# First gather stage of a graph layer: three TensorE pieces of a window move to the head of its next turn, and ScalarE's message rows go ahead of VectorE's own rows

## What was changed

On TensorE the sort's last column, the second batch's two count products and the keys' product of a window no longer stand ahead of the product that closes the next window's sum; they stand at the head of the next turn (`last_places`), behind it. The loop is peeled for that. On VectorE the second batch's positions (`rank_place` 1) go from the end of a turn into the next, behind `qm`, and the second batch's near count goes ahead of the first batch's positions. On ScalarE the copy and the store of the message rows (`us`) come ahead of the next window's transpose copy and the row loads, and VectorE's own rows (`rs`) now wait for that copy. TensorE's next write of `bMM` waits for `rs` too.

```diff
--- before.py
+++ after.py
@@ -973,17 +973,17 @@
                             normalise(v)
                         act.wait_ge(*S["qf"].done(w))
                         act.dma_start(qT_d[bass.ds(w, 1)].rearrange("t p d -> (t p) d"), qf[:]).then_inc(SD["outq"].sem, 16)
+                        act.wait_ge(*S["ur"].done(w))
+                        act.wait_ge(*SD["outU"].before(w))
+                        act.activation(us[:], bMM[:, 0:D], ACT.Copy).then_inc(S["us"].sem, 1)
+                        act.wait_ge(*S["us"].done(w))
+                        act.dma_start(tile_rows(table[1], w), us[:]).then_inc(SD["outU"].sem, 16)
                         if v is not None:
                             turned(v)
                             rank_load(act, R, 0, v, v * RB1)
+                            rank_load(act, R, 1, v, v * RB1 + 1)
                         act.wait_ge(*S["rs"].done(w))
-                        act.wait_ge(*SD["outU"].before(w))
-                        act.activation(us[:], bMM[:, 0:D], ACT.Copy).then_inc(S["us"].sem, 1)
                         act.dma_start(tile_rows(own[1], w), rs[:]).then_inc(SD["outR"].sem, 16)
-                        act.wait_ge(*S["us"].done(w))
-                        act.dma_start(tile_rows(table[1], w), us[:]).then_inc(SD["outU"].sem, 16)
-                        if v is not None:
-                            rank_load(act, R, 1, v, v * RB1 + 1)
 
                     load_x(0)
                     load_own(0)
@@ -1018,11 +1018,26 @@
                             last = pe.transpose(bT[:, j * P:(j + 1) * P], xs[:, j * P:(j + 1) * P], c("ident"))
                         last.then_inc(S["xTp"].sem, 1)
 
-                    def body(w, v, i, turn):
+                    def last_places(p):
+                        sort_put(pe, U, p, (3,))
+
+                        def keys_values():
+                            pe.wait_ge(*S["kf"].done(p))
+                            pe.wait_ge(*S["vx"].done(p))
+                            for j in range(2):
+                                last = pe.matmul(bKV[:, j * (P + 1):(j + 1) * (P + 1)], kf[:, j * P:(j + 1) * P], vx[:, j, :],
+                                                 start=False, stop=False, skip_group_check=True)
+                            last.then_inc(S["KV"].sem, 1)
+                        rank_count(pe, R, 1, p, keys_values)
+
+                    def body(p, w, v, i, turn):
 
                         over = edges_over(pe, v) if v is not None else None
+                        if p is not None:
+                            last_places(p)
                         pe.wait_ge(*S["xT"].done(w))
                         pe.wait_ge(*S["us"].before(w))
+                        pe.wait_ge(*S["rs"].before(w))
                         for j in range(2):
                             last = pe.matmul(bMM[:], xT[:, j * P:(j + 1) * P], wkv[:, j, :], start=(j == 0), stop=(j == 1))
                         last.then_inc(S["kv"].sem, 1)
@@ -1051,16 +1066,6 @@
                         if v is not None:
                             aggregate(pe, G, v, i, turn, 2)
                             turn_x(v)
-                        sort_put(pe, U, w, (3,))
-
-                        def keys_values():
-                            pe.wait_ge(*S["kf"].done(w))
-                            pe.wait_ge(*S["vx"].done(w))
-                            for j in range(2):
-                                last = pe.matmul(bKV[:, j * (P + 1):(j + 1) * (P + 1)], kf[:, j * P:(j + 1) * P], vx[:, j, :],
-                                                 start=False, stop=False, skip_group_check=True)
-                            last.then_inc(S["KV"].sem, 1)
-                        rank_count(pe, R, 1, w, keys_values)
                         if v is not None:
                             aggregate_end(pe, G, seen, v, over)
 
@@ -1068,11 +1073,14 @@
                     for g in range(NG):
                         aggregate(pe, G, 0, 0, 0, g)
                     aggregate_end(pe, G, seen, 0, edges_over(pe, 0))
-                    with pe.Fori(0, T // 2 - 1) as t2:
-                        body(t2 * 2, t2 * 2 + 1, 1, t2)
-                        body(t2 * 2 + 1, t2 * 2 + 2, 0, t2 + 1)
-                    body(T - 2, T - 1, 1, T // 2 - 1)
-                    body(T - 1, None, None, None)
+                    body(None, 0, 1, 1, 0)
+                    body(0, 1, 2, 0, 1)
+                    with pe.Fori(1, T // 2 - 1) as t2:
+                        body(t2 * 2 - 1, t2 * 2, t2 * 2 + 1, 1, t2)
+                        body(t2 * 2, t2 * 2 + 1, t2 * 2 + 2, 0, t2 + 1)
+                    body(T - 3, T - 2, T - 1, 1, T // 2 - 1)
+                    body(T - 2, T - 1, None, None, None)
+                    last_places(T - 1)
 
                 @block.vector
                 def _(dve):
@@ -1083,7 +1091,7 @@
                     hot_start(dve, G, R["b"][-1]["s"]["counted"].before(0))
                     seen = counter(dve, "b_dve_rounds")
 
-                    def body(w, v, more):
+                    def body(p, w, v, more):
                         over = edges_over(dve, v) if v is not None else None
                         dve.wait_ge(*G["sum"].done(w))
                         dve.tensor_scalar(dg[:], bAGG[:, D:D + 1], 1.0, None, ALU.max).then_inc(S["dg"].sem, 1)
@@ -1106,6 +1114,8 @@
                         dve.wait_ge(*S["q"].done(w))
                         dve.wait_ge(*S["qe"].before(w))
                         dve.tensor_scalar(qm[:], bQ[:, 0:D], 0.0, None, ALU.min).then_inc(S["qm"].sem, 1)
+                        if p is not None:
+                            rank_place(dve, R, 1, p, p * RB1 + 1)
                         rank_hot(dve, R, 0, w, w * RB1)
                         rank_turned(dve, R, 0, w)
                         if more:
@@ -1119,20 +1129,24 @@
                         rank_turned(dve, R, 1, w)
                         sort_make(dve, U, w, w * SB, (2, 3))
                         rank_near(dve, R, 0, w, w * RB1)
+                        rank_near(dve, R, 1, w, w * RB1 + 1)
                         rank_place(dve, R, 0, w, w * RB1)
                         rank_base(dve, R, 1, w)
-                        dve.wait_ge(*S["ur"].done(w))
+                        dve.wait_ge(*S["us"].done(w))
                         dve.wait_ge(*SD["outR"].before(w))
                         dve.tensor_tensor(rs[:], bMM[:, D:2 * D], r("gnn_b2"), ALU.add).then_inc(S["rs"].sem, 1)
-                        rank_near(dve, R, 1, w, w * RB1 + 1)
-                        rank_place(dve, R, 1, w, w * RB1 + 1)
                         if v is not None:
                             extra_onehots(dve, G, seen, v, over)
 
                     onehots(dve, G, 0)
                     onehots(dve, G, 1)
                     extra_onehots(dve, G, seen, 0, edges_over(dve, 0))
-                    over_windows(dve, body)
+                    body(None, 0, 1, True)
+                    with dve.Fori(1, T - 2) as w:
+                        body(w - 1, w, w + 1, True)
+                    body(T - 3, T - 2, T - 1, False)
+                    body(T - 2, T - 1, None, False)
+                    rank_place(dve, R, 1, T - 1, T * RB1 - 1)
         clear_semaphores()
         if upto <= 2:
             return
```

## What the kernel has to compute

```python
xn = layernorm(x)                                  # 12500 nodes x 256
h  = relu(sage(xn, src, dst, W_l1, b1, W_r1))      # sage: mean of the neighbours' rows by dst, then two products
g  = sage(h, src, dst, W_l2, b2, W_r2)             # 212500 gathered rows per sage
m  = linear_attention_block(xn)                    # q, k, v; k = elu(k)+1; kv = sum over all nodes of k (x) v
x  = x + g + m
x  = x + moe(layernorm(x), edge_index)             # 131072 edges, a GAT router, top 2 of 4 experts
```

## Baseline

| | us |
|---|---|
| median of 3 runs | 7918.19 (7917.05 to 7920.36) |
| profiled execution, its time and its span | 7916.73, 7914.9 |
| TensorE matmul busy in the span | 6067.3 (77%) |
| VectorE busy | 4950.3 (63%) |
| GpSimd busy | 4564.8 (58%) |
| ScalarE busy | 1442.3 (18%) |

### One profiled run, no edit

One profiled execution on the slowest core, in us unless ns is written; L12 is line 12 of the kernel. 1 busy time (PEld: TensorE's weight loads), 2 busy tenths in 40 slices (PEclk: granted clock), 3 DMA queues, 4 the chain that ended last, 5 costly groups with the idle time before them and its releaser, 6 DMA issues. The chain is left out here.

```text
span 7914.9 us, 114133 instructions
## 1 busy us (share of the span) xinstructions
PE 6067.3 (77%) x27841; PEld 4440.9 (56%) x27842; DVE 4950.3 (63%) x15043; ACT 1442.3 (18%) x3018; POOL 4564.8 (58%) x4622
## 2 busy tenths in 40 slices
PE   7978888888888887777777777777777999999100
PEld 4655555555555555555555555555556888888100
DVE  5458777787787786767767767767661010001698
ACT  2211111111111111111111111111111222222110
POOL 0047776666666765666655665656644777777110
PEclk9989889889889888888888888888888999999655
DMA  5135544444444443333333333333333222222329
GB/s 138 64 103 150 145 144 139 137 137 139 137 138 139 136 133 113 114 111 111 111 111 109 111 112 109 112 111 110 111 90 68 63 64 67 63 63 63 122 68 343
DMA packets 612615, 912.34 MB, mean 115 GB/s; under 512 B 197878, under 2 KB 431350, under 8 KB 612070
## 3 DMA queue, kind: packets, MB, share of 16 engines
q0 software_dynamic: 207264, 499.47, 23.2%
q10 hardware_dynamic: 225008, 282.69, 11.2%
q1 hardware_dynamic: 180310, 129.83, 5.5%
HBM read 745.35 MB, written 165.65 MB: 115 GB/s over the span
## 5 line engine op out<-in xcount | busy, mean ns | idle before, releaser
L650 POOL DMA_INDIRECT b_ring<-message_rows,b_src x1764 | 1765.8, 1001 | 1166.9 <-issue 613.2
L650 POOL DMA_INDIRECT c_ring<-message_rows,c_src x1764 | 1771.2, 1004 | 1156.8 <-PE bAGG L707 584.9
L1561 POOL DMA_INDIRECT got<-attention_rows,idx x1024 | 966.0, 943 | 478.1 <-issue 420.2
L707 PE MATMUL bAGG<-c_ring,c_hot 128*128 128x257 f32 x3528 | 950.9, 425 | 140.9 <-DVE lg L1407 130.4
L880 PE MATMUL bS<-c_place_col,c_place_row 128*128 128x512 f16 x2744 | 756.9, 427 | 231.9 <-DVE c_place_row L870 231.9
L1683 DVE TENSOR_TENSOR Y<-bY,rows 128x512 f32<-128x512 f32 x196 | 135.5, 691 | 1260.7 <-PE bY L1655 1260.7
L707 PE MATMUL bAGG<-b_ring,b_hot 128*128 128x257 f32 x3528 | 839.2, 387 | 96.1 <-DVE h L1095 71.9
L707 PEld LDWEIGHTS bAGG<-c_ring,c_hot 128*128 128x128 f32 x3528 | 744.6, 219 | 278.4 <-issue 152.1
L707 PEld LDWEIGHTS bAGG<-b_ring,b_hot 128*128 128x128 f32 x3528 | 677.3, 194 | 288.9 <-issue 167.6
L1644 PE MATMUL bH<-xT_d,mw 128*128 128x256 f32 x3136 | 703.2, 380 | 48.0 <-DMA xT_d<-x_second_norm_transposed 48.0
L1655 PE MATMUL bY<-mw,gh 128*128 128x256 f32 x3136 | 700.9, 379 | 0.0
(11 more groups left out here) (286 smaller groups left out, 9467.5 us busy)
## 6 DMA issues: line engine op xcount, KB each, us to landing
b_row<-in_ffn_dst_rows ACTq DMA_DIRECT2D x196, 256.0 KB
expert_rows<-Y ACTq DMA_DIRECT2D x98, 512.0 KB, 3.0
Yt<-expert_rows SPq DMA_DIRECT2D x98, 512.0 KB, 12.1
b_ring<-message_rows,b_src POOLq DMA_INDIRECT x1764
c_ring<-message_rows,c_src POOLq DMA_INDIRECT x1764
r<-own_rows ACTq DMA_DIRECT2D x196, 128.0 KB
c_row<-in_ffn_dst_rows ACTq DMA_DIRECT2D x98, 256.0 KB
got<-attention_rows,idx POOLq DMA_INDIRECT x1024, 2.4
```

What stands on the lines that cost most here:

```text
L650: pool.indirect_dma_start(out=out, out_offset=None, in_=tab, in_offset=bass.IndirectOffsetOnAxis(ap=idx, axis=0)).then_inc(s, 16)
L707: return pe.matmul(bAGG[:, 0:D + 1], hot, row, start=first_one, stop=False, skip_group_check=True)
L1561: pool.indirect_dma_start(out=got[h][:, k, :], out_offset=None, in_=heads_d, in_offset=bass.IndirectOffsetOnAxis(ap=idx[h][:, k:k + 1], ax ...
```

## Measured

Run time went down by 2.3%.

| | before | after |
|---|---|---|
| median of 8 runs, us | 7919.27 (7914.62 to 7928.56) | 7741.14 (7736.93 to 7749.08) |
| profiled execution, its time and its span, us | 7916.73, 7914.9 | 7743.14, 7741.4 |
| first to last sum of the changed stage (`dg`), us | 517.2 to 2995.1 | 516.0 to 2803.3 |
| one turn of that stage (97 of them), us | 25.55 | 23.58 |
| granted TensorE clock in that stretch | 0.91 | 0.97 |

The ratio is 0.9774, with a 95% interval from 0.9763 to 0.9784.

A forecast was written before the change was run, and what follows sets the result against it. The prediction took a ring of waits between TensorE and VectorE as the bound, then GpSimd at 24.0 us a turn instead of 25.7; 1.7 us over 97 turns, about 160 us, gave 7760 us, range 7680 to 7855.

The forecast's parts named there:

- The time: Whole kernel: 7760 us, from 1.7 us gained per turn over 97 turns, about 160 us.
- GpSimd as the next limit: First gather stage: 18 gathers at 1.30 us make 23.4 us a turn, estimated 24.0 us with losses at window edges.
- VectorE's turn of 22.8 us: VectorE in the changed stage: 25.7 us less waits of 2.3 and 0.6 us, keeping 1.3 us of loop issue.
- The range's low end of 7680 us: Whole kernel, if the changed stage's turn comes near VectorE's 22.8 to 23.2 us.
- The step that failed: End of VectorE's turn: its 2.3 us wait for the second count product delays the next turn; the change cuts that link.
- TensorE's work per turn: TensorE in the changed stage: its pieces only move, so its work per turn stays the same.
- The strongest way to slower: Turn's head: moved pieces delay key and value products, VectorE waits; half a microsecond more per turn, 7966 us; slower 0.04.
- Later stages are untouched: Stages behind the changed gather stage: the change does not touch them; the forecast gain comes from the 97 turns alone.

## Review

### Why the prediction came out right, and where its reason fell short

A turn is what an engine does for one window of 128 nodes. VectorE and TensorE are tied in a ring: VectorE's turn begins when TensorE's closing product ends the sum of a window (`bAGG`), and TensorE's products for the counts (`bP`), for the sort's columns (`bS`) and for the second sage (`bMM`) wait in turn for what VectorE makes.

**The main cause: the old kernel ran the first gather stage in turns that TensorE's falling clock kept long, and in the changed kernel TensorE no longer idles ahead of the products that the fall had made slow.** The stage's turn went from 25.55 to 23.58 us. The old order could turn in 23.5 us too, and did so at the start of its own trace, where GpSimd's gathers set the pace: from 520 to 709 us GpSimd was never held up for longer than 0.3 us. This is TensorE in the kernel before, around 700 us (start, duration, instruction, idle before and who ended it), first in a turn of 23.5 us, then in the turn that broke it, then in the next:

```profile
696.11 1.10 PE L799 MATMUL bP<-b_count,b_loT 128*128 128x98 f32 x8 [0.59 <-DVE b_count L780]
697.05 0.34 PE L804 MATMUL bKC<-b_hi,b_lo 128*128 128x98 bf16 x4
699.03 1.04 PE L880 MATMUL bS<-b_place_col,b_place_row 128*128 128x512 f16 x4 [1.64 <-DVE b_place_row L870]
699.91 1.88 PE L1049 MATMUL bMM<-wlr,hT 128*128 128x512 f32 x4
...
706.83 0.17 PE L728 MATMUL bAGG<-zeros 128*128 128x1 bf16 x1
...
719.65 1.10 PE L799 MATMUL bP<-b_count,b_loT 128*128 128x98 f32 x8 [0.69 <-DVE b_count L780]
720.59 0.34 PE L804 MATMUL bKC<-b_hi,b_lo 128*128 128x98 bf16 x4
722.58 1.89 PE L880 MATMUL bS<-b_place_col,b_place_row 128*128 128x512 f16 x4 [1.64 <-DVE b_place_row L870]
724.26 2.57 PE L1049 MATMUL bMM<-wlr,hT 128*128 128x512 f32 x4
...
744.65 1.10 PE L799 MATMUL bP<-b_count,b_loT 128*128 128x98 f32 x8 [1.64 <-DVE b_count L780]
745.59 0.34 PE L804 MATMUL bKC<-b_hi,b_lo 128*128 128x98 bf16 x4
747.58 1.89 PE L880 MATMUL bS<-b_place_col,b_place_row 128*128 128x512 f16 x4 [1.65 <-DVE b_place_row L870]
749.26 3.62 PE L1049 MATMUL bMM<-wlr,hT 128*128 128x512 f32 x4
...
758.02 0.17 PE L728 MATMUL bAGG<-zeros 128*128 128x1 bf16 x1
```

Twice TensorE waits for VectorE, for the counts and for the sort's third column. Until 709 us its products run at full clock behind these waits. In the turn of 722 us the column takes 1.89 us for 1.04, and the product for the second sage 2.57 for 1.88: the clock has dropped to the lower of its two levels. The granted clock, 1.00 from 650 to 700 us, is 0.90 from 900 to 950. These products lie in the ring, ahead of the sum that VectorE's next turn needs: from the third column to the closing product it is 7.8 us in the first turn and 10.4 in the last. Why the clock fell at 722 us and not at 699, behind nearly the same waits, stays open. With TensorE late, rows have always landed when it asks for them, so the 0.8 us for which it waited for rows ahead of the second group (at 715.00 us) is gone from the next turn; TensorE comes to the counts early against VectorE and idles 1.64 us there instead of 0.69, just ahead of the same products, and the clock falls there again. The long turn holds itself. Over the 89 turns behind 709 us the sort's products have a mean of 440 ns and the second sage's 914, against 380 and 592 from 640 to 709 us: with 16 of the first and 4 of the second in a turn, 16 x 0.06 + 4 x 0.32 = 2.2 us, and the turns are (2995.1 - 709.2)/89 = 25.7 us against 23.5. In the changed kernel's stage TensorE waits neither ahead of the counts nor ahead of the sort's columns, and the means are 380 and 592 ns again.

That the clock is the cause of the long turns and not a consequence is shown by the old order with eight products of zeros a turn put into those two waits: 7718 to 7720 us in all six runs, a granted clock of 1.00 from 1000 to 2500 us and turns of 23.58 us, though TensorE had more to do. That the missing waits are what keeps these products at full clock in the changed kernel is read from its trace; no run tested it by itself. The kernel before by itself took 7915 to 7937 us in 22 of its 26 runs and 7718 to 7730 us in the other four. The 20 runs of kernels with VectorE's part of the change (the second batch's positions taken in the next turn) show no second pace: each of these kernels keeps within 0.2%.

In the Trainium skill, TensorE: Matmul & The Clock Gate, the section "HAM oscillation — how this bites in real kernels" describes a kernel in which each wait for a transfer lets the clock fall, so that every next tile starts at the lower clock. The trace agrees in kind; here the waits were two short ones for another engine, and the penalty fed the next wait.

Point by point:

- **The time** (7760 forecast, 7741 measured) and **GpSimd as the next limit** (23.4 us of gathers, 24.0 with the windows' edges): right. The turn is 23.58 us, so the edge costs some 0.2 us and not 0.6. With one gather fewer per window the changed kernel took 7620.95 us, and the old one stayed at 7922.41: GpSimd paces the new stage and did not pace the old one at its slower pace.
- **What was luck in it**: the forecast holds only against the slower pace. The prediction did not know of two paces, and the eight runs of before that it was measured against were all at the slower one; any account that ends at GpSimd's pace gives the same time.
- **VectorE's turn of 22.8 us**, as the old turn less its waits of 2.3 and 0.6 us: a little high, since with 17 gathers a window the changed stage turned in 22.37 us. The range's low end of 7680 us fits a turn of 23.2 us; one of 22.8 would have given about 7640.
- **The step that failed** is that the wait of 2.3 us for the second count product is what the old order costs, so that cutting this wait is where the gain comes from. The kernel before itself shows otherwise, here in a turn at full clock and in one behind the fall of the clock:

```profile
659.31 0.56 DVE L823 TENSOR_TENSOR b_prod<-bP,b_hi 128x392 f32<-128x392 f32 x1 [0.94 <-PE bP L799]
...
782.54 0.57 DVE L823 TENSOR_TENSOR b_prod<-bP,b_hi 128x392 f32<-128x392 f32 x1 [2.25 <-PE bP L799]
```

At full clock the order costs 0.9 us of wait, in turns of 23.5 us that GpSimd paces; the rest of the 2.3 us was TensorE at the lower clock. With TensorE's pieces moved alone the kernel kept both paces (7728.5, 7728.6, 7930.8 and 7935.5 us), and at the faster one VectorE still waited 0.96 us there, in turns of 23.59 us. The prediction took TensorE's work per turn as fixed; it was not. The page before gave a sign of it: TensorE's granted clock stands at 8 and 9 tenths through the whole stage.
- **What frees the stage** is VectorE's part: with the second positions moved into the next turn, and nothing else, four runs took 7762 to 7771 us. VectorE then starts its turn as soon as the sum closes, TensorE waits for landing rows earlier in its turn, and no longer for VectorE's counts and columns ahead of the ring's products (with this part alone, from 800 to 2500 us, 14.7 us in 12 waits, and 250.2 us for rows). The clock still dips in the changed kernel (0.97 over the stage), but where TensorE waits for rows: in one turn a group's sum took 4.50 us behind a wait of 1.87, for 2.8 to 2.9 in most turns, while the second sage's product stayed at 1.88. TensorE's part and the earlier near count, on top of VectorE's positions, brought about 25 us (23.79 to 23.53 us a turn). GpSimd was not held up in either kernel; its gathers took 1.016 us on average in the one and 1.003 in the other, and why was not tried. ScalarE's part brought nothing (7736.0 us without it).
- **The strongest way to slower**, VectorE waiting at the head of its turn for the key and value products that the moved pieces hold back, is there but small: 43.5/75 = 0.6 us, in a turn that GpSimd paces.
- **"Later stages are untouched"** was not quite so: the second gather stage took 11.3 us more, at a granted clock of 0.84 for 0.86. The traces of all kernels with VectorE's part show this (2896 to 2900 us), those without it don't (2883 to 2886). Why was not tried.

Against the faster pace of the old order, 7718 to 7730 us, the change itself gains nothing: at 7737 to 7749 us it is a little slower, by about as much as the second gather stage lost. What it gains is that every run is at one pace.

### What to carry to other kernels

Where two engines hand work back and forth and TensorE idles just ahead of products in that ring, compare one product's duration between turns: if the same product takes 1.04 us in one and 1.89 in another, the ring's length is not the sum of its fixed pieces, and a wait may be the effect of the clock and not its own cost. Before an order is rebuilt, put a few harmless products into the idle time: here eight of zeros per turn brought the stage to the same 23.58 us a turn as the new order, and left the stage behind it as it was (2883.5 us, for 2896.6 with the new order). And look at the first turns of a stage beside its later ones, and at several runs: a pace that holds itself shows as two groups of times.

### What the runs showed of the hardware that had not been expected

- The same program has two paces 2.6% apart, side by side in one set of runs: 7718 to 7730 us and 7915 to 7937 us, at mean granted clocks of 0.898 to 0.900 and 0.875 to 0.876. The profiled execution of before passed from the first pace to the second at about 710 us and stayed there to the stage's end.
- More work made TensorE's stage shorter: from 1000 to 2500 us it was busy 1353.55 us with the zeros, at a clock of 1.00 and 23.58 us a turn, and 1247.91 us without them, at 0.90 and about 25.7.
- TensorE's idle time does not tell by itself what the clock does: the turn of 699 us had waits of 0.59 and 1.64 us and ran at full clock behind them, that of 722 us had 0.69 and 1.64 and did not. In the changed kernel a group's sum behind a wait of 2.36 us for rows, at 833 us, took 2.88 us, and one behind 1.87 us took 4.50.
